# Cross attention in one block with feed-forward and table attention, its projections three batches ahead; combination with norm and store by groups of four

## The edit

The cross attention moves into the block of the feed-forward. All its buffers lie in one arena, on places of the feed-forward's weights and hidden values that are read no more; keys, queries and values have four lanes instead of two. Behind the last feed-forward group TensorE transposes and projects for the first four batches (44 units, p = 0 to 43), and the table attention of the last group stands between these units at fixed places. Then the pairs of heads follow, with the projections three batches ahead: none stand beside batch 0 and none beside batches 13 to 15. The last steps of the table attention (tables 10 and 11, the sum, the two norms) stand between the steps of batches 1 to 7. SyncE loads the context instead of ScalarE. At the end the gathers are issued without a wait after every fourth batch, each batch has a semaphore of its own, a batch is weighed in place, and each group of four batches is normalised and stored as soon as it is complete. The functions of the cross attention (`keys`, `values`, `pair_scores` and the like) do the operations of before; waits name the new semaphores.

```diff
+W1, W2, H1, H2, W3, HA = 0, C * HID, 2 * C * HID, 2 * C * HID + HC * HID, 2 * C * HID + 2 * HC * HID, 2 * C * HID + 2 * HC * HID + HC * D
+ARENA = HA + (2 * HC + 2) * GN
...
+def place_ffn_weights(k, stack):
+
+    k.arena = k.sb(stack, "arena", [P, ARENA])
+    k.ffn = {name: k.arena[:, at:at + rows // P * cols].rearrange("p (c n) -> p c n", c=rows // P) for name, at, rows, cols in
...
+RING = FFN_RING
+LK = 4
+UNITS = 11
...
+        kT = in_arena(H2, P, LK, CH // 2, NJ)
+        v = in_arena(W3, JT, LK, 4, INNER)
+        qT = in_arena(H1 + 4104, P, LK, CH // 2, T)
...
                 sp.wait_ge(filled, unit(G - 1, "hidden", HC - 1) + 1)
                 load_cross_weights(k, sp, e_loaded)
-                sp.wait_ge(e_loaded, 16 * 4)
+                for b in range(NB):
+                    if b >= 2:
+                        sp.wait_ge(e_filled, e_unit[("I", 1), b - 2] + 1)
+                    sp.dma_start(ctx[:, b % 2, :, :], d["ctx_tok"][b]).then_inc(ctx_loaded[b % 2], 16)
...
+                    if b == NB - GB:
+                        pool.wait_ge(filled, G * FFN_UNITS)
+                        nc.gpsimd.memset(kvin[:, :, :, NJ:4 * JT], 0.0).then_inc(padded, 1)
+                        nc.gpsimd.memset(ex[:, :, NJ:4 * JT], 0.0).then_inc(padded, 1)
...
+                        pe.wait_ge(exped, NB * 4)
+                    for half in range(2):
+                        rows = slice(CW * half, CW * half + CW)
+                        mm = nc.tensor.matmul(sim_ps[0:T, half, 0:NJ], qT[rows, lane, p, :], kT[rows, lane, p, :],
...
+                def project(b, u):
+
+                    if u < 4:
+                        keys(b, u)
+                    elif u == 4:
+                        queries(b)
+                    elif u < 8:
+                        values(b, u - 5)
+                    elif u < 10:
+                        turn_inputs(b + 1, u - 8)
+                    else:
+                        values(b, 3)
...
+                def beside_projections(p):
+
+                    b = NB - GB
+                    if p == 1:
+                        turn_x(G - 1)
+                    if p == 32:
+                        scores(b)
+                    for i in range(3):
+                        if p == 34 + 3 * i:
+                            mix(b + i)
+                            scores(b + i + 1)
+                        if p == 35 + 3 * i:
+                            turn_mix(b + i)
+                    if p == 43:
+                        mix(b + 3)
 
...
                         output(g, j)
-                turn_x(G - 1)
-                for slot in range(FIRST, FIRST + GB + 2):
-                    for half in range(2):
-                        attention(G - 1, slot, half)
+                turn_inputs(0, 0)
+                turn_inputs(0, 1)
+                for p in range(LK * UNITS):
+                    project(*divmod(p, UNITS))
+                    beside_projections(p)
+                for b in range(NB + 1):
+                    new, proj, att, end = 0 < b < NB - LK, 0 < b <= NB - LK, b < NB, b > 0
+                    if att:
+                        pair_scores(b, 0)
+                    if b == 0:
+                        turn_mix(NB - 1)
+                    if end:
+                        pair_turn(b - 1, 3)
+                        turn_inverses(b - 1)
+                    if proj:
+                        keys(b + LK - 1, 0)
+                    if end:
+                        pair_mix(b - 1, 3)
+                    if proj:
+                        keys(b + LK - 1, 1)
+                    if att:
+                        pair_scores(b, 1)
+                        pair_turn(b, 0)
...
+                def beside_projections(p):
+
+                    n = G - 1
+                    if p == 1:
+                        root(sd, mv[:, 1, :], var3, (n + 1) * 7)
+                    if 3 <= p <= 30 and p % 3 == 0:
+                        wave(n * STEPS + p // 3 - 1)
+                    if p == 32:
+                        exponentials(n * GB)
+                    if p in (34, 37, 40):
+                        exponentials(n * GB + (p - 31) // 3)
+
...
+                    n = G - 1
+                    if (b, part) == (3, 1):
+                        wave(n * STEPS + 10)
+                        wave(n * STEPS + 11)
+                    if (b, part) == (6, 0):
+                        root(sd, mv[:, 1, :], var4, (n + 1) * 7)
+                    if (b, part) == (7, 1):
+                        root(sd, tok_mv[:, 1, n * GB:(n + 1) * GB], var_e, (n + 1) * 7)
+
...
-                for o in range(HC):
-                    beside_gates(G - 1, o)
-                for slot in range(2 * HC):
-                    beside_hidden(G - 1, slot)
+                keep_input(0, 0)
+                keep_input(0, 1)
+                for p in range(LK * UNITS):
+                    keep_projection(*divmod(p, UNITS))
+                    beside_projections(p)
...
+                def tables(n, i):
                     t = n * STEPS
-                    for i in range(3, 10):
-                        interpolate(t + i)
-                        if i + 3 < 10:
...
+                def attention(b):
+                    keep_mix(b)
+                    attend(b)
+
+                def join_and_count(n, half):
+                    interpolate(n * STEPS + 10 + half)
+                    join(n, half)
...
+                def beside_cross(b, part):
+
+                    n = G - 1
+                    if (b, part) == (1, 1):
+                        reduce(n * STEPS + 10)
+                    if (b, part) == (2, 1):
+                        reduce(n * STEPS + 11)
+                    if (b, part) == (4, 1):
+                        join_and_count(n, 0)
+                    if (b, part) == (5, 0):
+                        join_and_count(n, 1)
+                    if (b, part) == (5, 1):
+                        centre_out(n)
+                    if (b, part) == (6, 1):
+                        normalise_out(n)
+                    if (b, part) == (7, 0):
+                        centre_for_cross(n)
+                    if (b, part) == (7, 1):
+                        invert_for_cross(n)
...
+                        cross_normalise(0)
+                        cross_normalise(1)
                     for j in range(GB):
...
+                for i in range(3, 10):
+                    tables(G - 1, i)
+                    if i in (4, 8):
+                        cross_normalise(2 + i // 8)
+                for i in range(GB):
+                    attention(NB - GB + i)
+                    if i == 1:
+                        cross_normalise(LK)
+                for b in range(NB + 1):
+                    new, att, end = 0 < b < NB - LK, b < NB, b > 0
+                    if end:
...
+                        cross_normalise(b + LK)
+                    if att:
+                        row_max(b, 1)
+                        keep_pair(b, 0)
+                        row_max(b, 2)
+                        keep_pair(b, 1)
+                    beside_cross(b, 0)
+                    if end:
+                        cross_residual(b - 1)
+                    if att:
+                        row_max(b, 3)
+                        keep_pair(b, 2)
+                    beside_cross(b, 1)
+                dve.wait_ge(e_stats_counted, NB)
...
-def phase_combine(k, y, chosen, slot):
+def phase_combine_and_layernorm(k, y, chosen, slot):
...
+        gathered = [k.sem(f"g_gathered{n}") for n in range(NB)]
+        weighed, counted, centred = k.sem("g_weighed"), k.sem("g_counted"), k.sem("g_centred")
...
+            @block.sync
+            def _(sp):
+                for g in range(G):
+                    sp.wait_ge(normed, (g + 1) * GB)
+                    sp.dma_start(k.dram["out"][:, g * GB:(g + 1) * GB, :], k.x_tok[:, g * GB:(g + 1) * GB, :]).then_inc(stored, 16)
+                sp.wait_ge(stored, 16 * G)
+
             @block.gpsimd
             def _(pool):
                 for b in range(NB):
                     for n in range(TOP):
                         pool.indirect_dma_start(out=found[:, b, n, :], out_offset=None, in_=k.sorted_y,
-                                                in_offset=bass.IndirectOffsetOnAxis(ap=slot[:, n, b:b + 1], axis=0)).then_inc(gathered[b % 4], 16)
-                    if b % 4 == 3:
-                        for lane in range(4):
-                            pool.wait_ge(gathered[lane], (b // 4 + 1) * 32)
+                                                in_offset=bass.IndirectOffsetOnAxis(ap=slot[:, n, b:b + 1], axis=0)).then_inc(gathered[b], 16)
+                for b in range(NB):
+                    pool.wait_ge(gathered[b], TOP * 16)
+
...
+                def weigh(b):
+                    dve.wait_ge(gathered[b], TOP * 16)
+                    nc.vector.scalar_tensor_tensor(out=k.x_tok[:, b, :], in0=found[:, b, 0, :], scalar=chosen[:, 0, b:b + 1],
```

(187 more changed lines are left out.)

641 lines of the change are left out of this document (236 added, 405 removed).

## What the kernel has to compute

```python
x = _layernorm(x + _L0_ffn_ref(x, ...))      # silu(x w1) * (x w2), gelu(h1), gelu(h2), w3; hidden width 1024
x = _layernorm(x + _L1_attn_ref(x, ...))     # queries, keys, values by sine and cosine; causal, 16 heads of 16
x = _layernorm(x + _L1_xattn_ref(ctx_1024, x, ...))
x = _layernorm(x + _L1_ffn_ref(x, ...))      # 16 experts, the best 2 of each token, and a shared one

def _L1_xattn_ref(x, latents, Wq, Wkv, Wout, gm, bm, gl, bl):   # x: 375 context rows, latents: 112 tokens
    xn, ln = layernorm(x, gm, bm), layernorm(latents, gl, bl)
    q, kv = ln @ Wq, jnp.concatenate([xn, ln], axis=-2) @ Wkv
    k, v = jnp.split(kv, 2, axis=-1)                            # 8 heads of 64, 487 keys
    sim = q / scale @ k
    out = softmax(sim) @ v
    return out @ Wout
```

## Where the time went without the edit

| | us |
|---|---|
| median of 3 runs | 1960.91 (1956.14 to 1961.96) |
| profiled execution, its own time | 1960.69 |
| its span in the profile | 1959.0 |
| TensorE matmul busy (PE) | 1662.7 (85%) |
| VectorE busy (DVE) | 842.1 (43%) |
| ScalarE busy (ACT) | 679.5 (35%) |
| GpSimd busy (POOL) | 113.6 (6%) |

### Profiler output for the unedited kernel

The page is one execution under the profiler, slowest core; times in us unless marked ns, Lnnn a source line. Parts: engine busy times, 40 slices in busy tenths (PEclk is TensorE's granted clock), DMA queues, the critical chain, the costliest instruction groups (busy, mean ns, idle before and its releaser), DMA issues. The chain is left out here.

```text
span 1959.0 us, 24712 instructions
## 1 busy us (share of the span) xinstructions
PE 1662.7 (85%) x8075; PEld 1002.8 (51%) x8076; DVE 842.1 (43%) x2010; ACT 679.5 (35%) x1381; POOL 113.6 (6%) x182
## 2 busy tenths in 40 slices
PE   6867769999999999991289999999997998899930
PEld 5735544555555555551245555555555554666620
DVE  3649973019239239238423333333332521333344
ACT  1231131116436436434244445444443110222201
POOL 0000000000100100100100000000000140000032
PEclk8968969999999999995589999999996998999975
DMA  9003312000000000100000000000004721344422
GB/s 333 0 29 99 93 31 119 0 1 1 1 1 0 1 1 1 44 1 0 1 23 17 12 13 17 9 16 17 9 1 140 222 91 45 120 127 127 127 74 75
DMA packets 53894, 99.86 MB, mean 51 GB/s; under 512 B 5850, under 2 KB 35245, under 8 KB 53454
## 3 DMA queue, kind: packets, MB, share of 16 engines
q10 hardware_dynamic: 25472, 45.84, 7.5%
q1 hardware_dynamic: 25262, 45.51, 6.9%
q0 software_dynamic: 3072, 7.34, 1.2%
HBM read 81.63 MB, written 17.04 MB: 50 GB/s over the span
## 5 line engine op out<-in xcount | busy, mean ns | idle before, releaser
L828 PE MATMUL c_ring<-ha,ffn_h_then_e_weights 128*128 128x448 f32 x512 | 196.8, 541 | 3.3 <-DVE ha L1019 3.3
L828 PE MATMUL c_ring<-hb,ffn_h 128*128 128x448 f32 x512 | 195.2, 540 | 0.0
L1570 DVE TENSOR_REDUCE e_mx<-e_sim_ps 112x2 f32<-112x974 f32 x64 | 75.0, 1172 | 228.5 <-PE e_sim_ps L1366 228.5
L828 PEld LDWEIGHTS c_ring<-ha,ffn_h_then_e_weights 128*128 128x128 f32 x512 | 95.8, 190 | 94.9 <-issue 88.3
L828 PEld LDWEIGHTS c_ring<-hb,ffn_h 128*128 128x128 f32 x512 | 96.3, 190 | 91.5 <-issue 90.7
L1330 PE MATMUL e_ring<-ffn_h_then_e_weights,e_kvin 128*122 128x512 f32 x256 | 122.0, 600 | 0.0
L1315 PE MATMUL e_ring<-e_kvin,ffn_h_then_e_weights 128*128 128x487 f32 x256 | 119.9, 594 | 1.2 <-ACT e_kvin L1462 1.2
L814 PE MATMUL c_ring<-x_feat,ffn_w 128*128 128x448 f32 x256 | 101.9, 558 | 0.8 <-PEq L365 0.8
L1512 ACT ACTIVATE e_e<-e_sim_ps,e_mx 112x487 f32<-112x487 f32 x128 | 84.7, 672 | 1.0 <-DVE e_mx L1570 1.0
L2074 PE MATMUL t_y_ps<-f_weights,t_aT 128*128 (+1 forms) x264 | 66.4, 387 | 13.7 <-issue 10.8
L2145 DVE TENSOR_TENSOR x_feat<-t_gate_ps,t_b 128x352 f32<-128x352 f32 x44 | 23.1, 524 | 125.1 <-PE t_up_ps L2057 79.4
(11 more groups left out here) (314 smaller groups left out, 2866.1 us busy)
## 6 DMA issues: line engine op xcount, KB each, us to landing
t_b<-in_ffn_b ACTq DMA_DIRECT2D x44, 352.0 KB, 3.6
f_weights<-in_ffn_w SPq DMA_DIRECT2D x18, 704.0 KB, 8.4
ctx_feat<-in_ctx_feat ACTq DMA_DIRECT2D x16, 375.0 KB, 6.1
ctx_tok<-in_ctx_tok ACTq DMA_DIRECT2D x16, 375.0 KB
e_ctx<-in_ctx_tok ACTq DMA_DIRECT2D x16, 375.0 KB
sorted_x<-d_qk SPq DMA_DIRECT2D x11, 512.0 KB, 5.0
t_x<-sorted_x ACTq DMA_DIRECT2D x44, 128.0 KB, 3.0
sorted_y<-t_ys ACTq DMA_DIRECT2D x44, 128.0 KB, 3.3
```

Of the source, the lines that this page charges most:

```text
L828: mm = nc.tensor.matmul(ring[:, at, 0:GN], weight[:, c, o * P:(o + 1) * P], src[:, c, :], start=(c == 0), stop=(c == HC - 1))
L1570: nc.vector.tensor_reduce(mx[:, lane, 2 * p:2 * p + 2], sim_ps[0:T, :, 0:NJ], AX.X, ALU.max, negate=True).then_inc(maxed, 1)
```

## Forecast, written ahead of the run

TensorE was taken to bound the cross attention, with an idle stretch ahead set by VectorE's tables and serial attention. Savings of 70 us there and 22 us at the end gave 1869 us, range 1848 to 1896, faster 0.96.

## Measured

The kernel now needs 3.8% less time.

The kernel takes 1883.48 us (median of 4 runs, 1882.62 to 1886.53) where the kernel before took 1961.43 beside it (4 runs, 1956.14 to 1964.33): a ratio of 0.9616, with a 95% interval of 0.9599 to 0.9632. That is 78 us less; 92 had been forecast.

A forecast was written before the change was run, and what follows sets the result against it.

The forecast's parts named there:

- projections that cover the serial tables: Between feed-forward and cross attention: projections of four batches, some 68 us of work, fill TensorE's idle stretch, enough to cover the tables.
- The second part: the end: From the gathers to the store: no stops, one group's norm and a quarter store end near 1937 instead of 1959, saving 22 us.
- the 70 us forecast for the middle: Idle stretch and cross attention: 108.6 us less 12 own products, 10 stalls, 12 uncovered batches and 5 late steps.
- Stalls in the filled stretch: Between feed-forward and cross attention: table steps, waves and evictions of a three-bank ring wait for one another, 10 us allowed.
- The other two terms: In the filled stretch: some 68 us of projections move there, and table attention's own products stay, about 12 us at full clock.
- Batches without projections beside them: In cross attention: the pairs' chain sets about 17 us where TensorE has 13 us of work; three more batches cost 12 us.
- The late table steps between batches 1 to 7: In cross attention: these steps on VectorE and ScalarE may stall TensorE by 5 us.
- the whole idle stretch as gone, block change included: Between feed-forward and cross attention: all 108.6 us, closed by a block change and context load, counted as saved before deductions.
- The other way, a clock that stays at half: Filled stretch: fixed-order waits keep clock 0.54, 68 us projections and 52 us pairs about double; some 1985 us, slower chance 0.03.

## Afterwards

### Why the prediction was right, and where its sizes were off

The forecast was 1869 us (1848 to 1896); the kernel took 1883.5 where it had taken 1961.4. The direction and the mechanism were right: 78 us were saved of the 92 forecast.

**Main cause: projections that cover the serial tables.** Between the feed-forward's last product and cross attention's first, TensorE had been busy for only 20.5 of 108.6 us, at a mean granted clock of 0.54: the table attention of the last group, a chain on VectorE and ScalarE, had nothing beside it. The change puts the projections of four batches there. When those were put behind the tables again and the rest of the change was kept, the kernel took 1932.0 us instead of 1883.5: the cover alone is worth 48 us. TensorE stood 41 us for the tables in that run, and the projections then took 66.3 us.

**The second part: the end.** In the kernel before, with only the new gathers, norm and store by groups, the time fell by 22.8 us to 1936.6. The forecast was 22. In the traces of before and after the end is 19.8 us shorter: 6.8 us from gathers that no longer stop, 10.2 from the norm of one group instead of all between the last weighing and the store, 4.4 from a store of a quarter (3.5 us instead of 7.9 from its issue to the end of the block), less 1.0 since the last gather landed 2.7 us behind the end of its issue instead of 1.7, and 0.7 since ten more semaphores are cleared. GpSimd, which issues a gather each 1.24 us, now sets 39.5 of the end's 54.6 us.

**What of the 70 us forecast for the middle was mis-sized.** From the feed-forward's end to cross attention's last projection 59.6 us were saved, not 70.

- Stalls in the filled stretch had an allowance of 10 us. They cost 20: TensorE stood 13.4 us (96.46 long, 83.05 busy), and a granted clock of 0.93 in that stretch is, as an estimate, another 6.7 us (0.07 of 96.46). The other two terms were right to a few us: the projections are 65 us at full clock (forecast 68), the table attention's own products about 11 (12). The single largest stall, 4.34 us, came from a step of 0.2 us: a square root on ScalarE that stood behind two evictions of keys and a table load. With the root ahead of the evictions that wait was gone, and the first scores stood 5.7 us earlier.
- Batches without projections beside them were taken as 17 us each, against 13 for the pairs of another, so 12 us for three more. Batches 13 and 14 took 16.85, against 14.0 (30.28, less 16.26 for the projections). Batch 0 took 20.4, because it starts the pairs: its second scores wait 3.33 us for the first exponentials, and over the batch the granted clock was 0.75. In the kernel before, batch 0 took 26.6 with a batch's projections beside it, so 10.3 without: those stood in the place of these waits. The three cost 10.1 + 2 x 2.85 = 15.8 us, not 12.
- The late table steps between batches 1 to 7 were taken as 5 us and cost 6.3: 5.8 in batch 3, with a wait of 4.14 us of TensorE and products at a lower clock behind it, and 0.5 in batch 7. That they stand there at all is worth 11 us: with all of them ahead of batch 0 the kernel took 1894.5 us.
- One saving was not in the forecast: the projections of batch 0, which opened the cross attention before, took 21.2 us there and not 16.3, so 5.0 us more went.

These sizes account for the whole: of 108.1 us up to cross attention's first product, the filled stretch kept 96.46 less 65.0 of projections, so 31.4; 108.1 - 31.4 - 15.8 - 6.3 + 5.0 = 59.6.

**What the forecast had not seen: a saving that was only moved.** It took the whole idle stretch as gone, block change included. But 7.2 us of that were GpSimd's clearing of the ended scope's 97 semaphores. In the changed kernel those live on to the end of the cross attention, where 122 are cleared in 8.9 us instead of 25 in 1.7. So 7.2 us come back ahead of the routing. The 7.0 us behind the clearing, in which the first context was loaded and normalised with nothing beside it, are gone: SyncE now loads it before the feed-forward ends.

**The other way, a clock that stays at half,** did not happen. The forecast had named it as the strongest: waits in the fixed order keep the clock at 0.54, and the kernel takes some 1985 us. (At 0.54 its 120 us of work would take 102 us more, so 1971; 1985 is about what a doubling gives.) The granted clock rose from 0.54 to 0.93 in the filled stretch.

The parts that runs isolated are 22.8 (end), 48 (cover) and 11 (late steps between batches), together 82, if they add; the change saved 78. The rest, about -4, no run isolated. In the traces the items that are left come to the same: context load and first norm (+7), the opening projections (+5), three batches without projections (-16), while the clearing only moved. That the two agree so closely is partly chance: the traces of the same code differ by up to 4.8 us at the end of the feed-forward already.

### What to carry to other kernels

A serial stretch at the end of a stage is worth filling with the next stage's work that depends on little, here projections of several batches; count as its gain the filler's time at full clock, less waits and the slow clock behind them, and price the first batch of the following pipeline as a start, not as a steady one. Look in such a stretch for the tiny step that an engine does in its order behind large evictions: here a root of 0.2 us held VectorE for 6.2 us and TensorE for 4.3. A cost at a boundary, like clearing semaphores, is saved only if the items go away, not if the boundary is moved.

### What the runs showed of the hardware

- The clearing of semaphores by GpSimd went with their number: 25 in 1.7 us, 50 in 3.5, 60 in 4.2, 97 in 7.2, 122 in 8.9, about 0.07 us each, with all engines standing.
- A wait of TensorE cost more than itself: the same 16 transposes took 3.25 us, at a granted clock of 0.50 (the lower of its two levels), behind a wait of 4.34, and 1.75 at 1.00 without one; four products of scores took 1.97 us at 0.50 behind waits of 3.33 and 21.89, and 1.07 at 1.00 without.
- The gathers, 112 rows of 1 KB each, were issued by GpSimd every 1.24 us, 0.94 of it busy, in groups of eight with stops between them as well as in one row of 32. With the stops the last batch's had landed 1.7 us behind the end of their issue; without them the first four batches' had landed in 1.75 to 1.85, batch 11's in 2.5 and the last in 2.7. Why the late ones take longer stays open.
